# The last chunk of a recurrent layer taken through its second half in three parts

### What does this kernel compute?

```python
xn = ln(x); sx = shift(xn) - xn
x5 = xn + sx * (maa + tanh((xn + sx*maa_x) @ w1) @ w2)        # five mixes
w, r, k, v, g = decay(x5[1]), x5[3]@Wr, x5[0]@Wk, x5[2]@Wv, silu(x5[4]@Wg)
for t in range(64):                                           # per head: an 8x8 state s
    a = k_t[:, None] * v_t[None, :]
    out_t = r_t @ (u * a + s);  s = a + w_t * s
att = groupnorm(out) * gn_w + gn_b
x = x + (att * g) @ Wo
xn2 = ln(x); sx2 = shift(xn2) - xn2
rr = sigmoid((xn2 + sx2*ffn_r) @ Fr)
kk = relu((xn2 + sx2*ffn_k) @ Fk) ** 2
x = x + rr * (kk @ Fv)
```

### Which lines change?

The last chunk (8) is cut into three parts of 128 tokens, numbered 8, 9 and 10, from `gate` on. Each part has its own product tile (`pa`, `pb`, `pc`), so its head variance is summed in `pa` too and its squares lie in `mix`. The parts' second norm is made on VectorE with `bn_stats` and `bn_aggr` in place of ScalarE's two accumulating passes; the power stays on GpSimd. The orders of the last stages are written out by hand for each engine. The result of each part is stored by itself.

```diff
+SUBS = 3
+DVE_TAIL = [("rs1", 7), ("shift2", 6), ("a3", 7), ("sc2", 7), ("mix4", 8), ("rs2", 7), ("sc3", 7), ("rs3", 7),
+            ("rk", 8), ("out", 6), ("a0", 8), ("sc0", 8), ("gate", 7), ("bonus", 8), ("a1", 8), ("rs0", 8),
+            ("res", 7), ("sc1", 8), ("a2", 8), ("rs1", 8), ("sc2", 8), ("rs2", 8), ("shift2", 7), ("a3", 8),
+            ("sc3", 8), ("rs3", 8), ("gate", 8), ("gate", 9), ("out", 7), ("gate", 10), ("res", 8), ("st2", 8),
+            ("res", 9), ("res", 10), ("nrm2", 8), ("st2", 9), ("st2", 10), ("nrm2", 9), ("shift2", 8),
+            ("nrm2", 10), ("shift2", 9), ("shift2", 10), ("out", 8), ("out", 9), ("out", 10)]
+PE_TAIL = [("WO", 7), ("BO", 8), ("S0", 8), ("T2", 7), ("S1", 8), ("RR", 7), ("S2", 8), ("KK", 7), ("S3", 8),
+           ("VR", 8), ("Y2", 7), ("WO", 8), ("WO", 9), ("WO", 10), ("T2", 8), ("T2", 9), ("RR", 8), ("T2", 10),
+           ("RR", 9), ("KK", 8), ("KK", 9), ("RR", 10), ("Y2", 8), ("KK", 10), ("Y2", 9), ("Y2", 10)]
+ACT_TAIL = [("r", 8), ("w", 8), ("sq", 7), ("rstd", 7), ("st2", 7), ("nrm2", 7), ("xn2", 7), ("rr", 7),
+            ("tg", 8), ("sq", 8), ("kk", 7), ("rstd", 8), ("xn2", 8), ("xn2", 9), ("rr", 8), ("xn2", 10),
+            ("rr", 9), ("kk", 8), ("rr", 10), ("kk", 9), ("kk", 10)]
+def part(k):
+    if k < LAST:
+        return k, 0, extent(k)[1]
+    n = extent(LAST)[1] // SUBS
+    return LAST, (k - LAST) * n, n
+def schedule(table, tail):
+    return [(name, i - lag) for i in range(NCH + LAGS) for name, lag in table
+            if 0 <= i - lag < NCH and (name, i - lag) not in tail] + tail
...
+        def product(k):
+            return pc if k < LAST else (pa, pb, pc)[k - LAST]
...
-            def c_res(c, p):
-                dve.wait_ge(wo_done, c + 1)
+            def c_res(k, _):
+                c, at, n = part(k)
+                dve.wait_ge(wo_done, k + 1)
                 dve.wait_ge(res_in, 16 * (c + 1))
-                n = extent(c)[2]
-                dve.tensor_tensor(xres[:, 0:n, :], xres[:, 0:n, :], pc_tok[:, 0:n], ALU.add).then_inc(x2_ready, 1)
+                res = xres[:, tile_span(k), :]
+                dve.tensor_tensor(res, res, product_tok(k)[:, 0:n // P], ALU.add).then_inc(x2_ready, 1)
...
+            def c_moments(k, _):
+                dve.wait_ge(x2_ready, k + 1)
+                t = tiles(k)[0]
+                dve.bn_stats(out=bn[:, t, 0:6], in_=xres[:, t, :]).then_inc(bn_done, 1)
+                dve.wait_ge(bn_done, k - LAST + 1)
+                dve.bn_aggr(out=bn[:, t, 6:8], in_=bn[:, t, 0:6]).then_inc(bn_summed, 1)
+                dve.wait_ge(bn_summed, k - LAST + 1)
+                dve.wait_ge(xhat2_ready, LAST)
+                dve.tensor_scalar(out=var2[:, t:t + 1], in0=bn[:, t, 7:8], scalar1=float(E), scalar2=E * EPS,
+                                  op0=ALU.mult, op1=ALU.add).then_inc(moments_ready, 1)
+            def c_norm(k, _):
+                dve.wait_ge(scale2_ready, k + 1)
+                dve.wait_ge(t2_done, LAST)
+                t = tiles(k)[0]
+                dve.tensor_scalar(out=xhat2[:, t, :], in0=xres[:, t, :], scalar1=bn[:, t, 6:7], scalar2=rs2[:, t:t + 1],
+                                  op0=ALU.subtract, op1=ALU.mult).then_inc(xhat2_ready, 1)
...
             def c_sq(c, p):
                 act.wait_ge(summed, NQ * (c + 1))
-                if c >= 1:
+                if c >= 1 and c != LAST:
                     act.wait_ge(y2_done, c)
                 n = extent(c)[1]
-                act.activation(sq[:, :, 0:n], patt[:, :, 0:n], ACT.Square).then_inc(sq_ready, 1)
+                act.activation(squares(c)[:, :, 0:n], patt[:, :, 0:n], ACT.Square).then_inc(sq_ready, 1)
...
             def var(c, p):
                 pe.wait_ge(sq_ready, c + 1)
-                if c >= 1:
+                if c == LAST:
+                    pe.wait_ge(sg_ready, c + 1)
+                elif c >= 1:
                     pe.wait_ge(gated, c)
...
-            for i in range(NCH + LAGS):
-                for name, lag in PE_ORDER:
-                    if 0 <= i - lag < NCH:
-                        stages[name](i - lag, (i - lag) % 2)
+            for name, c in schedule(PE_ORDER, PE_TAIL):
+                stages[name](c, c % 2)
```

More of the change, by code:

```diff
@@ L122, in build @@
         mean2 = sb("mean2", [P, TT])
+        bn = sb("bn", [P, SUBS, 8])
         var2 = sb("var2", [P, TT])
@@ L154, in build @@
         gated, out_ready, u_put, fv_put, ln_put = [sem(n) for n in ("gated", "out_ready", "u_put", "fv_put", "ln_put")]
+        bn_done, bn_summed, moments_ready = [sem(n) for n in ("bn_done", "bn_summed", "moments_ready")]
         wv_summed, wv_centered, s0_summed, s0_centered = [sem(n) for n in ("wv_summed", "wv_centered", "s0_summed", "s0_centered")]
@@ L193, in wait_x5, with ends, tiles, span @@
                 engine.wait_ge(x5_ready[n], min(c + 1, FILL) if n in BY_DMA else c + 1)
+        def ends(k):
+            return min(k, LAST)
+        def tiles(k):
+            _, at, n = part(k)
+            return range(at // P, (at + n) // P)
+        def span(k):
+            _, at, n = part(k)
+            return slice(at, at + n)
+        def tile_span(k):
+            return slice(tiles(k)[0], tiles(k)[-1] + 1)
+        def product(k):
+            return pc if k < LAST else (pa, pb, pc)[k - LAST]
+        def product_tok(k):
+            return product(k)[:, :, :].rearrange("p a (t e) -> p (a t) e", e=E)
+        def squares(c):
+            return mix if c == LAST else sq
         def tokens(dram, c):
@@ L253, in store_x2 @@
                     return
-                sp.wait_ge(out_ready, 1)
-                sp.dma_start(tokens(out, c), ob[:, 0:extent(c)[2], :]).then_inc(out_stored, 16)
+                for k in range(LAST, PARTS):
+                    sp.wait_ge(out_ready, k - LAST + 1)
+                    sp.dma_start(tokens(out, c)[:, tile_span(k), :], ob[:, tile_span(k), :]).then_inc(out_stored, 16)
             load_x(0, 0)
@@ L302, in add_xn, with scale1, scale2 @@
                 pool.dma_start(x5[:, x5_slot(n), :, 0:nt], xn[:, c % 2, :, 0:nt], accum_op=ALU.add).then_inc(x5_added[n], 16)
-            def token_scale(c, var, rs, done, var_ready, used):
-                pool.wait_ge(var_ready, c + 1)
+            def scale1(c):
+                pool.wait_ge(var1_ready, c + 1)
                 if c >= 1:
-                    pool.wait_ge(used, c)
+                    pool.wait_ge(xhat_ready, c)
                 n = extent(c)[2]
-                pool.tensor_tensor(rs[:, 0:n], var[:, 0:n], neg_half[:, 0:n], ALU.pow).then_inc(done, 1)
+                pool.tensor_tensor(rs1[:, 0:n], var1[:, 0:n], neg_half[:, 0:n], ALU.pow).then_inc(scale1_ready, 1)
+            def scale2(k):
+                if k < LAST:
+                    pool.wait_ge(var2_ready, k + 1)
+                else:
+                    pool.wait_ge(moments_ready, k - LAST + 1)
+                if k >= 1:
+                    pool.wait_ge(xhat2_ready, ends(k))
+                t = tile_span(k)
+                pool.tensor_tensor(rs2[:, t], var2[:, t], neg_half[:, t], ALU.pow).then_inc(scale2_ready, 1)
             def put_s0(c, q):
@@ L333, in _ @@
                 "ay": add_y, **{f"ad{n}": (lambda c, n=n: add_xn(c, n)) for n in ADDED},
-                "rd1": lambda c: token_scale(c, var1, rs1, scale1_ready, var1_ready, xhat_ready),
-                "rd2": lambda c: token_scale(c, var2, rs2, scale2_ready, var2_ready, xhat2_ready),
+                "rd1": scale1, "rd2": scale2,
                 **{f"s0{q}": (lambda c, q=q: put_s0(c, q)) for q in range(NQ)}}
[L337 to L340, removed]
+            for name, c in schedule(POOL_ORDER, POOL_TAIL):
+                stages[name](c)
         @block.vector
@@ new lines, in c_norm, with c_shift @@
+            def c_norm(k, _):
[4 more added lines that the diff above has]
+                                  op0=ALU.subtract, op1=ALU.mult).then_inc(xhat2_ready, 1)
+            def c_shift(k, _):
+                dve.wait_ge(xn2_ready, k + 1)
+                c, at, n = part(k)
+                first = FIRST[c] + at // L
+                seqs = [ap[:, :, span(k)].rearrange("p a (b t) -> p a b t", t=L) for ap in (sx2, xn2)]
+                if k >= LAST:
+                    dve.wait_ge(y2_done, LAST)
+                dve.tensor_tensor(seqs[0][:, :, :, 0], prev_sb[:, 0, :, first:first + n // L], seqs[1][:, :, :, 0], ALU.subtract)
@@ L509, in c_shift, with c_out @@
                     ins.then_inc(done, 1)
[L511 to L516, removed]
+            def c_out(k, _):
+                dve.wait_ge(y2_done, k + 1)
+                dve.wait_ge(trr_ready, k + 1)
+                n = part(k)[2]
+                made = trr[:, tile_span(k), :]
+                dve.scalar_tensor_tensor(out=made, in0=made, scalar=1.0, in1=product_tok(k)[:, 0:n // P],
@@ L532, in _, with moments @@
                 **{f"rs{q}": (lambda c, p, q=q: b_read(c, p, q)) for q in range(NQ)},
[L533 to L537, removed]
```

(124 more changed lines are left out.)

68 lines of the change are left out of this document (28 added, 40 removed).

### What did one profiled run look like?

How to read it: one execution, slowest core, us unless ns; L and a number is a source line. 1 busy time by engine, 2 the same in 40 slices (tenths; PEclk the granted TensorE clock), 3 DMA queues, 4 the chain that set the end, 5 groups by cost and what they waited for, 6 DMA issues and landing times.

```text
span 560.1 us, 5698 instructions
## 1 busy us (share of the span) xinstructions
PE 461.0 (82%) x1952; PEld 258.5 (46%) x1952; DVE 475.4 (85%) x492; ACT 287.6 (51%) x623; POOL 88.2 (16%) x91
## 2 busy tenths in 40 slices
PE   0786989899799989998999989997999698557444
PEld 0473454464365336544555445543655364334232
DVE  1337899999999999999999999999999999777221
ACT  5244176478437752775376546646463636332331
POOL 0000000310420042114201320214021211000000
PEclk9996899999999998999799979997999799759859
DMA  8180192687487547772877279806980788100200
GB/s 289 64 202 1 56 210 46 148 209 179 66 207 188 112 68 181 161 181 46 192 183 182 39 154 211 189 15 125 210 214 3 133 173 183 37 29 0 37 0 28
DMA packets 26692, 69.32 MB, mean 124 GB/s; under 512 B 1576, under 2 KB 19624, under 8 KB 24232
## 3 DMA queue, kind: packets, MB, share of 16 engines
q1 hardware_dynamic: 19416, 54.55, 38.8%
q0 software_dynamic: 7248, 14.42, 15.2%
HBM read 46.15 MB, written 12.19 MB: 104 GB/s over the span
## 4 chain that ended last, share of the span: by engine, by line
PE 36%; issue 28%; DVE 21%; ACT 5%; POOL 5%; DMA 4%; SPq 0%; POOLq 0%; DVEq 0%
PE pa L747 9%; PE pc L754 9%; DVE kv L464 7%; PE pc L747 3%; DVE x L389 3%; POOL out L330 3%; PE patt L888 3%; DVE kv L472 2%; DVE kv L454 2%; DMA vrep<-v_scratch 2%; PE pb L814 2%; PE pc L739 2%; PE pb L857 2%; ACT ob L578 1%; PE pa L785 1%
## 5 line engine op out<-in xcount | busy, mean ns | idle before, releaser
L464 DVE TENSOR_TENSOR_SCAN kv<-w_sb,kv 128x512 f32<-128x512 f32 (+2 forms) x144 | 147.1, 1083 | 0.0
L747 PE MATMUL pa<-x,large_sb 128*128 128x512 f32 (+2 forms) x288 | 128.4, 593 | 2.5 <-DVE x L398 2.0
L747 PEld LDWEIGHTS pa<-x,large_sb 128*128 128x128 f32 x288 | 59.1, 212 | 61.6 <-issue 48.5
L472 DVE TENSOR_TENSOR kv<-kv,r_sb 128x2048 f32<-128x2048 f32 (+2 forms) x36 | 73.7, 2048 | 0.4
L454 DVE TENSOR_TENSOR kv<-vrep,k_sb 128x2016 f32<-128x2016 f32 (+2 forms) x36 | 71.7, 2012 | 0.1
L321 POOL COPY kv<-s_sb 128x32 f32<-128x32 f32 (+2 forms) x36 | 30.7, 853 | 181.4 <-PE patt L888 159.2
L785 PE MATMUL pb<-th,w_sb 32*128 32x512 f32 (+2 forms) x108 | 40.9, 683 | 18.3 <-DVE x L389 18.3
L389 DVE SCALAR_TENSOR_TENSOR x<-pb,vec_sb,sx 128x512 f32<-128x512 f32 (+2 forms) x72 | 46.1, 681 | 11.0 <-PE pb L785 6.3
L302 POOL DMA_DIRECT2D x<-xn x21 | 19.7, 936 | 178.2 <-DVE x L389 178.2
L547 ACT ACTIVATE ob<-xres 128x256 f32<-128x256 f32 x32 | 12.9, 405 | 59.7 <-DVE xres L496 59.7
L311 POOL TENSOR_TENSOR rs<-var,neg_half 128x4 f32<-128x4 f32 (+2 forms) x18 | 31.8, 1769 | 64.7 <-ACT var L554 64.6
(11 more groups left out here) (89 smaller groups left out, 736.0 us busy)
## 6 DMA issues: line engine op xcount, KB each, us to landing
vrep<-v_scratch SPq DMA_DIRECT2D x12, 2048.0 KB, 13.9
x<-xn POOLq DMA_DIRECT2D x18, 512.0 KB, 7.4
vrep<-v_scratch SPq DMA_DIRECT2D x4, 1536.0 KB, 10.7
x_tok<-in_x SPq DMA_DIRECT2D x6, 512.0 KB, 9.8
v_scratch<-v_sb SPq DMA_DIRECT2D x12, 256.0 KB
xres<-in_x SPq DMA_DIRECT2D x6, 512.0 KB, 4.2
out<-xres SPq DMA_DIRECT2D x6, 512.0 KB, 15.6
out<-trr POOLq DMA_DIRECT2D x6, 512.0 KB, 7.7
```

The lines of the kernel that those rows point to most:

```text
L464: ins = dve.tensor_tensor_scan(flat, w_sb[:, p, q % HF, 0:nb].rearrange("p b t -> p (b t)"), flat, 0.0, ALU.mult, ALU.add)
L472: dve.tensor_tensor(flat, flat, r_sb[:, p, q % HF:q % HF + 1, 0:n].broadcast_to([P, G4, n]), ALU.mult).then_inc(rs_ready, 1)
L747: ins = pe.matmul(dst[:, m, 0:n], w(a)[:, m * P:(m + 1) * P], src[:, a, 0:n], start=(a == 0), stop=(a == HF - 1))
```

### What were the times without the change?

| | before |
|---|---|
| time, median of 2 | 556.83 us |
| profiled execution, its own time / its span | 561.95 us / 560.1 us |
| mean granted TensorE clock | 0.92 |
| TensorE busy | 461.0 us (82%) |
| VectorE busy | 475.4 us (85%) |
| ScalarE busy | 287.6 us (51%) |
| GpSimd busy | 88.2 us (16%) |

### Faster or slower?

The kernel now needs 2.8% less time.

| | before | after |
|---|---|---|
| time, median | 557.01 us (10 executions) | 542.09 us (11 executions, 538.15 to 544.44) |
| ratio to before, 95% interval | 1 | 0.9716 (0.9683 to 0.9748) |
| profiled execution, its own time / its span | 561.95 / 560.1 us | 544.44 / 542.6 us |

Ratios, here and in the experiments, compare the fast executions alone, those within 1.5% of the fastest of their kernel, while medians are over all. The ratio is 15.8 us of 557 (14.0 to 17.7); the medians differ by 14.9. Everything ahead of chunk 7's gate is nearly the same work in both kernels (only chunk 8's product `bonus`, 0.94 us, moved behind it), but it does not take the same time in each execution, so the traces are compared from that gate on: chunk 7's gate begins at 474.95 us before and 474.40 after, chunk 8's at 522.30 and 517.74, the span ends at 560.1 and 542.6.

The account below looks back on a forecast made before the run. VectorE bounds the kernel up to about 480 us, behind that waits between stages do. Gate 5 us earlier plus last stretch 12 us shorter make 17 less: 556.8 - 17 = 540 us, stated as 540.5, range 535.5 to 547.5.

Parts of the forecast that it names:

- First term: Before chunk 8's gate: its scans and products fill VectorE's residual and shift waits (3.74, 3.89 us); gate about 517, 5 us earlier.
- Second term: From chunk 8's gate to the end: three parts cover each other's waits, 26 us in place of 37.8, 12 less.
- one tile's chain: Ahead of T2: the 7.6 us gap of three tiles' residual, moments, power and normalization shrinks to one tile's, partly filled by WO.
- The rival: Chunk 7's TensorE products keep chunk 8's gate near 522, parts save only 8 of 37.8 us: about 549 us; within 2%: 0.12.

### Why was the prediction right?

It forecast 540.5 us, from 556.8 less 17; measured were 542.09 us, and by the ratio 15.8 us less. In the traces, counted from the previous chunk's gate (the scaling of its summed heads), it is 16.95 us. That this is so near 17 is in part luck: the first of its two terms came out 1.0 us smaller than forecast, the second 0.9 us larger than its 12.

The main cause is that the last chunk's second half, which nothing could overlap with, was cut into three parts that overlap with each other. With all else kept and the chunk in one part, the stretch from the last chunk's gate to the end took 34.91 us in the trace; in three parts it took 24.86. That is 10.05 of the 16.95 us. The rest: 4.0 us from the order ahead of the last gate and 3.2 us from the second norm on VectorE (38.09 to 34.91 us in one part), less the 0.3 us by which TensorE's products ran longer in the one execution with one part and the norm on ScalarE. These sizes come from traces, one execution of each kernel. The times show the order, not the 10.05: one part against three is 0.983 to 0.9716 with the norm on VectorE (6.3 us) and 0.9941 to 0.9748 with the norm on ScalarE (10.8 us, by the traces 9.1), and in neither pair do the intervals overlap.

**What bounds the end.** The prediction read the last 38 us as one chain of stages in which TensorE works for 16.4 us and waits for the rest. It held: TensorE's work stayed nearly the same (15.2 us), and of 21.4 us without work 9.6 were left.

**First term, the gate 5 us earlier.** It was 4.0 us, against the previous chunk's gate. The mechanism was as argued: VectorE's two waits, 3.74 and 3.89 us, became 1.19 and 0.56 us, and with the old orders put back alone the distance was 47.41 us again (43.34 changed). Counted from the previous chunk's gate, the recurrence's last reading ended 4.85 us earlier (37.84 to 32.99), and the last head sums began 5.68 us earlier (41.52 to 35.84). Before, they stood behind the previous chunk's last product and began 3.68 us after the reading's end; now they stand ahead of it, and lose 2.85 us behind the product before that one (KK), where the prediction said that some of the gain would be lost. VectorE's order and TensorE's were not put back one by one, so their shares stay open. The prediction did not see a second place: ScalarE's order puts the previous chunk's ReLU and square (2.1 us) between the last chunk's squares and the table load for its scale. From squares to gate took 6.58 us in place of 4.91, so 1.7 us of the gain stayed there. That loss is read from the two traces; no run took it away.

**Second term, 26 us for the last stretch.** It took 24.86. The first part's gate was 1.31 us (estimate 1), the products 15.2 (16.4), the gaps between the first WO and the last Y2 4.2 (4.5; 519.05 to 538.45 is 19.4 us, of which 15.2 busy), the last output 0.9 (1), and from there to the end 3.2 (3.1). Of the 4.2 us, 1.17 are not at the norm, where the estimate put them all: they stand ahead of the third WO, which waits for a gate that VectorE does behind the previous chunk's output.

The term that was sized worst is the products, which were taken as staying at 16.4. The 1.2 us are all in WO, which took 4.54 us before and 3.39 in three parts; transposes and RR together took 6.1 us in both kernels, KK and Y2 together 5.7. Before, TensorE had been idle for 4.87 us ahead of WO, and its granted clock was 0.50 from 526 to 528 us, in the middle of WO; after, it had been idle for 1.30 us, and the clock stayed at 1.00 through all three WO. These are the two levels, 1.2 and 2.4 GHz. The clock fell after the change too: it was 0.51 from 525.08 to 531.83 us, behind the waits at the third WO and the first transposes, and 1.00 from there to 538.45, where TensorE was busy for 6.56 of 6.62 us. In the run with three parts and the norm on ScalarE, where TensorE had waited more, it was 0.51 from 521.93 to 534.19 us, and eight matmuls of KK took 1.91 us that took 1.05 at 1.00. The Trainium skill, page "TensorE: Matmul & The Clock Gate", section "Part 1: The HAM clock gate", says that the default is the throttled state and that activity releases it; the trace agrees as far as it goes, with 0.51 behind waits and 1.00 in the dense piece.

**What the prediction left out.** It did not price the norm's engine, but booked the whole 7.6 us gap ahead of the transposes under "one tile's chain". The norm on VectorE is a term of its own: 3.2 us in one part, 4.1 us with three, by the traces. With the norm left on ScalarE the last stretch took 28.96 us, so the 26 us were reached only with it. In one part the times show it as well (0.9941 and 0.9830, intervals apart); with three parts they do not (0.9748 and 0.9716, intervals overlap). It had been expected, before that run, that ScalarE, idle there, would hide the norm; it did not, since in the order that was run its queue also holds the copies out of PSUM and the tanh that the parts need.

**The rival.** It put the end at 549 us, with the gate held near 522 by the previous chunk's products and 8 us saved behind it. The first half did not happen: the gate came at 517.74 us. The second was not far from what the parts give alone, 10.05 us; the norm's 3.2 us came on top.

**The price of small parts.** VectorE's busy time in the last stretch went from 8.4 to 16.1 us, partly because the norm moved there and the previous chunk's output now lies in it, and partly because a scaling over 384 columns took 0.616 us and one over 128 columns 0.349, so three cost 1.05. From these two it is an estimate that about 0.22 us of each instruction does not depend on its length: (384 x 0.349 - 128 x 0.616) / 256. The Trainium skill, page "VectorE: DVE Perf Modes", section "The TRN2 errata — SBUF-src ops pay a fixed extra latency per instruction", says that many small tiles pay this per tile; the trace agrees. What it cost the kernel is not shown by a run of its own. VectorE was idle for over three quarters of the stretch before, but after the change TensorE's waits of 1.17, 1.43 and 1.14 us all ended on VectorE.

### What carries over to other kernels?

A software pipeline over chunks runs dry at its last chunk: look at the stretch behind the last overlapped stage, and compare the busiest engine's work in it (here 16.4 us of TensorE) with its length (37.8 us). If the difference is waits from stage to stage, cut that chunk into parts with a product tile (accumulator) each and write the order of the end by hand, so that each engine has another part to do while one waits. Then place each stage on an engine whose queue is free between the parts, and look at what of the previous chunk still stands in each engine's queue ahead of the last one.

### What did the runs show of the hardware?

The same instructions ahead of chunk 7's gate took different times in single executions: the gate began at 469.50, 469.85, 472.57, 474.40 and 479.09 us in five kernels with the same work there, in four of them in the same order. Much of it arises early: the first chunk's gate began at 84.82, 84.85, 84.51, 85.80 and 91.55 us. What causes it was not tried. The spread of nearly 10 us is as large as the main term, so the parts of the gain could be told apart only from a common point inside the traces. From that point on the agreement was close: the gate distance was 43.29 to 43.34 us in four kernels.

A part's `bn_stats` over 128x256 took 0.43 us and `bn_aggr` 0.18 us on VectorE; on ScalarE the two accumulating passes over the same tile took 0.42 and 0.51 us, each with 0.18 or 0.19 us for reading the accumulator.

From the end of the last sum to the end of the span it was 3.1 us in each of the three kernels that store the last 384 tokens at once, and 2.3, 2.3 and 3.2 us in the three that store them in parts: a smaller last store did not make it shorter each time.
